# Record gathers and plain row stores in a balanced expert layer, with ranged semaphore clears

### What is the reference?

```python
# x = x + _L1_ffn_ref(_layernorm(x), ...)          the argument is called feat below
norm = layer_norm(feat, ln_g, ln_b)
scores = norm @ centroids.T
sort_by_expert = balanced_assignment(scores)        # every token goes to exactly one expert
routed = feat[sort_by_expert].reshape(E, C, D)
h = layer_norm(routed, ln_g, ln_b)
h = gelu(einsum('ecd,edf->ecf', h, w1) + b1[:, None, :])
h = einsum('ecf,efd->ecd', h, w2) + b2[:, None, :]
out = routed + h
return out.reshape(T, D)[inv].reshape(x.shape)      # back in token order; the caller adds x
```

### Which lines change?

Semaphores are cleared in runs of adjoining numbers, one instruction for each run. The experts' rows are stored to DRAM as records of three rows of 512 bytes (normed, x, feature), so that one gather brings 1536 bytes for each token; GpSimd no longer adds x and feature in the scores block, and VectorE adds them, and b2, in the experts block, ahead of the product's result. The result is then a complete output row and goes out by an indirect store with no add. Gathers run four experts ahead, three before.

```diff
@@ retire
-            for sem in Signal.live:
-                pool.sem_clear(sem)
+            numbers = sorted(sem.num for sem in Signal.live)
+            first = 0
+            for n in range(1, len(numbers) + 1):
+                if n == len(numbers) or numbers[n] != numbers[n - 1] + 1:
+                    pool.sem_clear(range(numbers[first], numbers[n - 1] + 1))
+                    first = n
@@ scores_block
-                        sp.wait_ge(summed.sem, b + 1)
                         store_rows(sp, b)
-            @block.gpsimd
-            def _(pool):
-                for b in range(BATCH):
-                    pool.wait_ge(outer[b % 2].scaled.sem, b // 2 + 1)
-                    nc.gpsimd.tensor_tensor(x[:, seq(b), :], x[:, seq(b), :], feat[:, seq(b), :], ALU.add
-                                            ).then_inc(summed.sem, 1)
@@ balanced_experts_block
-    AHEAD_ROWS = 3
+    AHEAD_ROWS = 4
-        rows = sb("be_rows", [P, E1, SHARE_TILES, CH])
+        rows = sb("be_rows", [P, E1, SHARE_TILES, KINDS, CH])
...
-                        pool.indirect_dma_start(rows[:, e, t, :], None, normed, of(e, t)).then_inc(gathered[e].sem, 16)
-                def add(e):
+                        pool.indirect_dma_start(rows[:, e, t, :, :].rearrange("p k c -> p (k c)"), None, record_rows, of(e, t)
+                                                ).then_inc(gathered[e].sem, 16)
+                def store(e):
                     pool.wait_ge(ot_ready.sem, e + 1)
                     for t in range(SHARE_TILES):
-                        pool.indirect_dma_start(out_rows, of(e, t), o_tm[:, e, t, :], None, compute_op=ALU.add
-                                                ).then_inc(added.sem, 16)
+                        pool.indirect_dma_start(out_rows, of(e, t), o_tm[:, e, t, :], None).then_inc(stored.sem, 16)
...
+                def add_kept(e):
+                    base = o_tm[:, e, :, :]
+                    nc.vector.tensor_tensor(base, rows[:, e, :, 1, :], rows[:, e, :, 2, :], ALU.add
+                                            ).then_inc(based.sem, 1)
+                    dve.wait_ge(based.sem, 2 * e + 1)
+                    nc.vector.tensor_tensor(base, base, b2[:, e, :].unsqueeze(1).broadcast_to([P, SHARE_TILES, CH]),
+                                            ALU.add).then_inc(based.sem, 1)
                 def take_out(e):
+                    dve.wait_ge(based.sem, 2 * e + 2)
                     dve.wait_ge(down_mm.sem, e + 1)
                     nc.vector.tensor_tensor(o_tm[:, e, :, :], ps[:, 6 + e % 2, :].rearrange("p (t c) -> p t c", c=CH),
-                                            b2[:, e, :].unsqueeze(1).broadcast_to([P, SHARE_TILES, CH]), ALU.add
-                                            ).then_inc(ot_ready.sem, 1)
+                                            o_tm[:, e, :, :], ALU.add).then_inc(ot_ready.sem, 1)
...
                     if e + 1 < E1:
                         take_rows(e + 1)
+                        add_kept(e + 1)
                     take_out(e)
@@ program, store_rows
-                sp.dma_start(normed_v[:, seq, :], norm[:, seq, :]).then_inc(kept, 16)
-                sp.dma_start(out[b].rearrange("(t p) c -> p t c", p=P), x[:, seq, :]).then_inc(based, 16)
+                for k, rows in enumerate((norm, x, feat)):
+                    sp.dma_start(records_v[:, seq, k, :], rows[:, seq, :]).then_inc(kept, 16)
```

More of the change, by code:

```diff
@@ L1661, in scores_block @@
         score_sb = [sb(f"sc_s{n}", [E1, SEQ]) for n in range(2)]
-        held, holding, summed = sb("sc_held", [P, 1]), sig("sc_holding"), sig("sc_summed")
+        held, holding = sb("sc_held", [P, 1]), sig("sc_holding")
         n_t, n_ready, score_mm, score_ready = sig("sc_nt"), sig("sc_nr"), sig("sc_mm"), sig("sc_sr")
@@ L2094, in _, with balanced_experts_block @@
                 dve.wait_ge(tokens_ready.sem, 1)
-def balanced_experts_block(nc, tokens, normed, kept, based, w1_in, w2_in, b2_in, out, vecs, m1):
-    AHEAD_ROWS = 3
+KINDS = 3
+def balanced_experts_block(nc, tokens, records, kept, w1_in, w2_in, b2_in, out, vecs, m1):
+    AHEAD_ROWS = 4
     with ExitStack() as ctx:
@@ L2109, in balanced_experts_block @@
         b2 = sb("be_b2", [P, E1, CH])
-        rows = sb("be_rows", [P, E1, SHARE_TILES, CH])
+        rows = sb("be_rows", [P, E1, SHARE_TILES, KINDS, CH])
         h_cm, hidden = sb("be_h", [P, 2, SHARE]), sb("be_hid", [P, HIDS1, SHARE])
         o_tm = sb("be_ot", [P, E1, SHARE_TILES, CH])
-        b_loaded, added = sig("be_bl"), sig("be_ad")
+        b_loaded, stored, based = sig("be_bl"), sig("be_st"), sig("be_bs")
         w_loaded, gathered = [sig(f"be_wl{n}") for n in range(E1)], [sig(f"be_ga{n}") for n in range(E1)]
@@ L2118, in balanced_experts_block @@
         out_rows = out.rearrange("b n c -> (b n) c")
+        record_rows = records.rearrange("n k c -> n (k c)")
         b2_row = b2_in.rearrange("e c -> (e c)").rearrange("(a n) -> a n", a=1).broadcast_to([P, E1 * CH])
@@ L2129, in gather @@
                     for t in range(SHARE_TILES):
-                        pool.indirect_dma_start(rows[:, e, t, :], None, normed, of(e, t)).then_inc(gathered[e].sem, 16)
-                def add(e):
+                        pool.indirect_dma_start(rows[:, e, t, :, :].rearrange("p k c -> p (k c)"), None, record_rows, of(e, t)
+                                                ).then_inc(gathered[e].sem, 16)
+                def store(e):
                     pool.wait_ge(ot_ready.sem, e + 1)
                     for t in range(SHARE_TILES):
-                        pool.indirect_dma_start(out_rows, of(e, t), o_tm[:, e, t, :], None, compute_op=ALU.add
-                                                ).then_inc(added.sem, 16)
-                pool.wait_ge(kept, 16 * BATCH)
+                        pool.indirect_dma_start(out_rows, of(e, t), o_tm[:, e, t, :], None).then_inc(stored.sem, 16)
+                pool.wait_ge(kept, 16 * KINDS * BATCH)
                 for e in range(AHEAD_ROWS):
                     gather(e)
-                pool.wait_ge(based, 16 * BATCH)
                 for e in range(E1):
@@ L2144, in _ @@
                         gather(e + AHEAD_ROWS)
-                    add(e)
-                pool.wait_ge(added.sem, 16 * E1 * SHARE_TILES)
+                    store(e)
+                pool.wait_ge(stored.sem, 16 * E1 * SHARE_TILES)
             @block.sync
@@ L2161, in turn_rows @@
                     for t in range(SHARE_TILES):
-                        last = nc.tensor.transpose(ps[:, e % 2, t * P:(t + 1) * P], rows[:, e, t, :], ident)
+                        last = nc.tensor.transpose(ps[:, e % 2, t * P:(t + 1) * P], rows[:, e, t, 0, :], ident)
                     last.then_inc(rows_t.sem, 1)
@@ L2210, in take_rows @@
                                             ALU.mult, ALU.add).then_inc(h_ready.sem, 1)
+                def add_kept(e):
[5 more added lines that the diff above has]
+                                            ALU.add).then_inc(based.sem, 1)
                 def take_out(e):
+                    dve.wait_ge(based.sem, 2 * e + 2)
                     dve.wait_ge(down_mm.sem, e + 1)
                     nc.vector.tensor_tensor(o_tm[:, e, :, :], ps[:, 6 + e % 2, :].rearrange("p (t c) -> p t c", c=CH),
-                                            b2[:, e, :].unsqueeze(1).broadcast_to([P, SHARE_TILES, CH]), ALU.add
-                                            ).then_inc(ot_ready.sem, 1)
+                                            o_tm[:, e, :, :], ALU.add).then_inc(ot_ready.sem, 1)
                 dve.wait_ge(b_loaded.sem, 16)
                 take_rows(0)
+                add_kept(0)
                 for e in range(E1):
@@ L2277, in program @@
             keys_lo = nc.dram_tensor("keys_lo", [E1, TOKENS], mybir.dt.uint16).ap()
-            normed = nc.dram_tensor("normed", [TOKENS, CH], F32).ap()
+            records = nc.dram_tensor("records", [TOKENS, KINDS, CH], F32).ap()
             feat, norm = sb("feat", [P, TOKENS // P, CH]), sb("norm", [P, TOKENS // P, CH])
@@ L2287, in _ @@
                     sp.wait_ge(m4_loaded.sem, 16)
-            kept, based = nc.alloc_semaphore("kept"), nc.alloc_semaphore("based")
-            normed_v = normed.rearrange("(t p) c -> p t c", p=P)
+            kept = nc.alloc_semaphore("kept")
+            records_v = records.rearrange("(t p) k c -> p t k c", p=P)
             def store_rows(sp, b):
                 seq = slice(b * TILES, (b + 1) * TILES)
-                sp.dma_start(normed_v[:, seq, :], norm[:, seq, :]).then_inc(kept, 16)
-                sp.dma_start(out[b].rearrange("(t p) c -> p t c", p=P), x[:, seq, :]).then_inc(based, 16)
+                for k, rows in enumerate((norm, x, feat)):
+                    sp.dma_start(records_v[:, seq, k, :], rows[:, seq, :]).then_inc(kept, 16)
             def store_last(sp):
@@ L2301, in program @@
             assignment_block(nc, scores, keys_hi, keys_lo, tokens, store_last, m1, m4)
```

(2 more changed lines are left out.)

### What did one profiled run look like?

The page is one execution under the profiler, slowest core; times in us unless marked ns, Lnnn a source line. Parts: engine busy times, 40 slices in busy tenths (PEclk is TensorE's granted clock), DMA queues, the critical chain, the costliest instruction groups (busy, mean ns, idle before and its releaser), DMA issues. The chain is left out here.

```text
span 2352.3 us, 22652 instructions
## 1 busy us (share of the span) xinstructions
PE 1650.6 (70%) x6458; PEld 711.5 (30%) x6458; DVE 1470.5 (63%) x3462; ACT 1397.7 (59%) x2634; POOL 172.1 (7%) x131
## 2 busy tenths in 40 slices
PE   4778599999998344777767777777777765322274
PEld 2333244444443101222223222332232222122243
DVE  6554353535444699877788877887777712568820
ACT  3564243434333397899978999798999944300021
POOL 0000000000001000000000000000000000134367
PEclk9999799999999555566767665676667788555587
DMA  3000255555553101101011010110101010230043
GB/s 135 1 0 0 55 147 145 140 144 142 141 151 99 50 28 38 71 19 69 22 45 62 14 66 21 68 39 24 58 19 66 4 49 4 58 51 0 1 118 35
DMA packets 55069, 141.09 MB, mean 60 GB/s; under 512 B 7696, under 2 KB 22416, under 8 KB 52336
## 3 DMA queue, kind: packets, MB, share of 16 engines
q1 hardware_dynamic: 48160, 134.53, 18.8%
q0 software_dynamic: 5632, 4.20, 1.3%
q10 hardware_dynamic: 1152, 0.92, 0.3%
HBM read 122.18 MB, written 17.43 MB: 59 GB/s over the span
## 5 line engine op out<-in xcount | busy, mean ns | idle before, releaser
L1435 DVE CUSTOM_DVE_ANT_0 sa_lg<-sa_e,sa_lg 128x1024 f32<-128x1024 f32 (+7 forms) x512 | 387.0, 756 | 163.3 <-ACT sa_lg L1347 163.1
L1215 PE MATMUL sa_ps<-sa_k1s,sa_q1s 72*128 72x512 bf16 (+3 forms) x768 | 296.4, 454 | 233.1 <-DVE sa_nmax L1426 195.9
L1337 ACT ACTIVATE sa_e<-sa_e,sa_nmax 128x1024 f32<-128x1024 f32 (+7 forms) x512 | 401.9, 785 | 48.4 <-DVE sa_nmax L1426 48.1
L1426 DVE CUSTOM_DVE_ANT_0 sa_e<-sa_ps,sa_mask 128x1024 f32<-128x1024 f32 (+7 forms) x512 | 385.3, 753 | 37.5 <-PE sa_ps L1215 35.6
L1355 ACT ACTIVATE sa_p<-sa_ps 128x512 f32<-128x512 f32 x576 | 337.5, 603 | 112.2 <-PE sa_ps L1249 58.4
L1347 ACT ACTIVATE sa_lg<-sa_e,sa_sum 128x1024 f32<-128x1024 f32 (+7 forms) x512 | 401.1, 783 | 2.1 <-DVE sa_prod L1435 1.6
L1246 PE MATMUL sa_ps<-sa_q2s,sa_k2s 75*128 75x512 bf16 (+3 forms) x768 | 298.4, 425 | 93.6 <-ACT sa_p L1355 70.0
L863 DVE TENSOR_TENSOR mx_hw<-mx_spread,mx_h 128x512 f32<-128x512 f32 x256 | 176.4, 691 | 251.1 <-ACT mx_h L770 243.0
L770 ACT ACTIVATE mx_h<-mx_ps 128x512 f32<-128x512 f32 (+1 forms) x264 | 156.9, 597 | 285.5 <-PE mx_ps L706 276.6
L706 PE MATMUL mx_ps<-mx_f,m 128*128 128x512 f32 x512 | 263.2, 596 | 1.1 <-ACT mx_h L770 1.1
L719 PE MATMUL mx_ps<-mx_hw,m 128*128 128x512 f32 x512 | 262.0, 594 | 0.7 <-DVE mx_hw L863 0.7
(11 more groups left out here) (317 smaller groups left out, 1873.6 us busy)
## 6 DMA issues: line engine op xcount, KB each, us to landing
mx_spread<-mx_spill SPq DMA_DIRECT2D x256, 256.0 KB, 3.9
sa_q1s<-sa_spill_q SPq DMA_DIRECT2D x96, 96.0 KB
sa_k1s<-sa_spill_k SPq DMA_DIRECT2D x96, 96.0 KB
sa_q2s<-sa_spill_q SPq DMA_DIRECT2D x48, 192.0 KB
sa_k2s<-sa_spill_k SPq DMA_DIRECT2D x48, 192.0 KB
m<-m_in SPq DMA_DIRECT2D x1, 4256.0 KB
be_w<-w_in SPq DMA_DIRECT2D x16, 256.0 KB, 6.3
sa_spill_q<-sa_qp SPq DMA_DIRECT2D x4, 768.0 KB, 13.2
```

Source lines behind the costliest of these rows:

```text
L1215: last = nc.tensor.matmul(out[:, col:col + w], q_ring[:, c % 2, local, i * P:(i + 1) * P], k_ring[:, c % 2, local, col:col + w], start=Tru ...
L1337: nc.scalar.activation(e[:, u % 5, 0:w], e[:, u % 5, 0:w], ACT.Exp, scale=-1.0, bias=nmax[:, b % 2, i, h:h + 1], accum_out=sums[:, b % 2, ...
L1426: nc.vector.tensor_tensor_reduce(out=e[:, u % 5, 0:w], in0=slot_of("unit", u)[:, 0:w], in1=mask_wide[:, SEQ - w:SEQ], scale=1.0, scalar=3. ...
L1435: nc.vector.tensor_tensor_reduce(out=lg[:, u % 2, 0:w], in0=e[:, u % 5, 0:w], in1=lg[:, u % 2, 0:w], scale=1.0, scalar=0.0, op0=ALU.mult, ...
```

### How fast was the old version?

| what | value |
|---|---|
| time, median of 3 runs | 2353.48 us (2353.42 to 2355.28) |
| profiled execution: its own time, its span | 2354.1 us, 2352.3 us |
| GpSimd busy, share of the span | 172.1 us, 7% |
| first gather starts (tile view) | 2242.6 us |
| first four results start on VectorE (timeline) | 2263.73, 2271.78, 2279.83, 2287.88 us |
| last four results start on VectorE (timeline) | 2295.94, 2309.81, 2320.81, 2328.86 us |
| gather on GpSimd, min, median, max | 942, 947, 1184 ns, x32 |
| longest part of the chain from 2180 us on | the output adds, 29.0% of that stretch |

### What was predicted before the run?

GpSimd's issuing bounded the end before; TensorE's 8.05 us between first results was to set the pace after. Clears 12 plus end 15 minus 1 for wider stores gave 26 us less: 2328 us, range 2318 to 2340.

### Faster or slower?

Change in run time: -1.6%.

The changed kernel takes 2319.45 us in the median of four runs (2310.20 to 2322.32), beside 2354.38 us for the kernel before in four runs of the same sessions. The ratio is 0.9839, with a 95% interval of 0.9818 to 0.9859, so the gain is 37.9 us of 2354.38 (33 to 43 us); the two medians lie 34.9 us apart.

What follows compares the result with a forecast made beforehand.

Steps and rivals of the forecast that it cites:

- both stretches that were named: The two semaphore clears, 12 us to gain, and the end of the kernel, 15 us to gain.
- the clears: Gaps after linear attention and the last score store: 6 us of single clears in each, nearly all removed, 12 us gained.
- the end: Experts' end: GpSimd catches up with plain stores, so the stage ends near 2336.5 us against 2352.3 us, 15 us less.
- scores block: Wider record stores run beside scores and assignment and may cost 1 us.
- a store at a gather's cost: Experts' end: a store without the add costs 1.25 us with its issue; if as much as an add, about 2338 us.
- TensorE's pace of 8.05 us: Experts' end: TensorE sets the pace with 8.05 us between first results, putting the last result at 2323 us.
- VectorE's two new adds: Experts block: two more VectorE adds of 0.7 us for each expert fit in its idle time.
- The way to a slower kernel: GpSimd's gather time grows with bytes to 2.85 us, 32 gathers add 61 us, about 2400 us; chance of slower 0.04.

### Why was the prediction wrong in its size?

The forecast was 2328 us, 26 us less than before; 2319.45 us was measured, and the ratio puts the gain at 37.9 us. The range reached down to 2318 us, so it allowed a gain of 35.5 us at most. The direction held, and both stretches that were named gave a gain; one gain was missed altogether, and the clears and the end were sized too small. By stretch, forecast and measured: clears 12 and 14.9 us, end 15 and 17.4 us, scores block -1 and +4.0 us, assignment nothing and 1.2 us.

**The main cause of the gain: GpSimd's issuing at the end.** Before, VectorE started the last expert's result 14.4 us before GpSimd could start the last of its adds, since each of 32 indirect adds took 1.555 us of GpSimd and 0.30 us of issue. A plain indirect store takes 0.972 us, and the time from the first gather to the end fell from 109.7 to 92.3 us, 17.4 us less. With only the add put back in the changed kernel, that stretch took 109.2 us and the kernel 15.8 us more. The forecast had a store at a gather's cost and a gather of 1536 bytes at the cost of one of 512 bytes; both hold (0.972 and 0.946 us).

It had the last result 80.4 us behind the first gather with TensorE's pace of 8.05 us; 79.6 us were measured. It gave this stretch 15.8 us and rounded it to 15; 17.4 us were measured, as the last result came 0.8 us sooner than forecast, and the last store stood 4.8 us behind it and 7.9 us before the end, where 5 and 8.4 us were forecast.

One part of the forecast's reasoning does not hold as said: that the results come at TensorE's pace because the stores are cheaper. With the add put back and the gathers still four experts ahead, the last result also came at 79.6 us, where it had been 86.3 us with the gathers three ahead. What the cheaper store changed is how far GpSimd is behind the last result: 20.7 us with the add put back, 4.8 us without it.

**The step that failed: the removed GpSimd add was taken to be worth nothing, and the block it stood in to lose 1 us.** The add of `x` and `feat` on GpSimd was off the chain, but VectorE's centring beside it (the subtraction of each row's mean, which reads two operands from SBUF) took 2.22 us instead of 1.22 us, in four batches, and VectorE leads that block. Without the add the block is 4.0 us shorter (55.25 to 51.26 us), and the wider record stores cost nothing there. With a GpSimd add of the same size put back on unrelated data, the centring took 2.22 us again and the block up to its third score store 46.9 us, as before, against 43.4 us; with an add of 3.41 us the centring took 3.29 us, each time ending 1.08 us after GpSimd. What was left of it then was the same 1.08 us for an overlap of 1.14 us and of 2.21 us, so VectorE waits for GpSimd to end and does not merely run slower beside it. The Trainium skill says so in its page "SBUF — State Buffer", in "SBUF: two separate sides" and "Who interferes with whom": the port pair that the two engines share is an exclusive lock held for the whole instruction, and a VectorE operation with two SBUF inputs contends for it with a GpSimd operation that reads SBUF, one with a single input, outside VectorE's two-port modes, does not. These traces agree: the reduction beside the same add took 1.22 us with and without it. The rows to see it by were there before the change: one operation of the same shape at 2.22 us in this place and at 1.23 us in another.

**The clears were undersized.** Twice in the program all semaphores are cleared, one by one before and in ranges now. The forecast set 6 us for the single clears in each of the two gaps of 8.55 and 11.2 us, and left 2.5 and 5.2 us to barriers and the store's landing. With ranged clears alone in the kernel before, the gaps are 1.56 and 3.29 us, so the clears cost 7.0 and 7.9 us, 14.9 us in all instead of 12. That is 0.069 us for each clear saved. Their number, 102 and 119, could be counted before; their price is known only from these runs.

**VectorE's two new adds fit in its idle time**, as forecast: TensorE's pace of 8.05 us for an expert is unchanged.

**The way to a slower kernel**, a gather whose GpSimd time grows with its bytes, did not come about: 32 gathers took 32.2 us of GpSimd after and 30.9 us before.

**What stays open.** The assignment stage is 1.2 us shorter, and it is nearly as much shorter (0.9 us) with the ranged clears alone: VectorE's wait for the scores' load is 0.77 instead of 1.90 us there. Why the load lands sooner was not tried. Nor was a plain store with the gathers three experts ahead, so what the fourth gather ahead adds to the 17.4 us at the end is not known. The whole-kernel times spread by 2 to 13 us within a kernel; in the profiles the difference lies in linear attention (its end between 244.7 and 248.5 us) and in the two stages behind it, and up to 1.4 us in the last block (111.1 us from the first gather to the end with the ranged clears alone, against 109.7 us), so parts under 4 us are read from their own stretch here and not from the medians.

### What carries over to other kernels?

When one engine issues all the indirect transfers, write down its issue time for each kind beside the time at which the last result is ready: the distance between the last result and the last transfer is what a cheaper kind of transfer can shorten (from 14.4 to 4.8 us here). What else is won must come from earlier results (here 6.7 us), so look at what holds those up on its own. Before an operation on GpSimd is called free, compare VectorE's two-operand operations beside it with the same shape elsewhere. And single semaphore clears between stages add up: count them. Here one range in place of 102 clears took 7.0 us off a gap of 8.55 us.

### What did the runs show of the hardware beyond that?

An indirect store of 128 rows of 512 bytes with an add kept GpSimd for 1.555 us and landed 3.3 us after its issue, one without kept it for 0.972 us and landed after 2.3 us (medians). For gathers the bytes of a row did not matter to GpSimd (0.947 us at 512, 0.946 at 1536 bytes), only to the landing (2.5 and 3.5 us).

VectorE's new adds seem to hold up GpSimd's issues; no run was made for this, it is read from the times alone. The GpSimd timeline of the changed kernel around the second expert:

```profile
2242.85 0.95 POOL L2130 DMA_INDIRECT be_rows<-records,tokens  x1 [0.30 <-issue]
2244.10 1.22 POOL L2130 DMA_INDIRECT be_rows<-records,tokens  x1 [0.30 <-issue]
...
2258.77 0.95 POOL L2130 DMA_INDIRECT be_rows<-records,tokens  x1 [0.30 <-issue]
2260.02 1.45 POOL L2136 DMA_INDIRECT x_out<-be_ot,tokens  x1 [0.30 <-issue]
```

And VectorE's adds of two SBUF tiles at these times:

```profile
2243.09 0.68 DVE L2213 TENSOR_TENSOR be_ot<-be_rows 128x512 f32<-128x512 f32 x1
2243.81 0.69 DVE L2216 TENSOR_TENSOR be_ot<-be_ot,be_b 128x512 f32<-128x512 f32 x1
...
2259.20 0.68 DVE L2213 TENSOR_TENSOR be_ot<-be_rows 128x512 f32<-128x512 f32 x1
2259.91 0.69 DVE L2216 TENSOR_TENSOR be_ot<-be_ot,be_b 128x512 f32<-128x512 f32 x1
```

The gather at 2242.85 us and the one at 2258.77 us were under way when the first add began, and kept their 0.95 us. The issues at 2244.10 and 2260.02 us began while the second add ran, and took 0.27 and 0.48 us more than their kinds' medians. In both cases that is some 0.1 us less than what the second add still had to run (0.40 and 0.58 us). A longer issue shows once for each of the eight experts, 3.3 us in all, and no other of the 64 issues took over 0.05 us more than its kind's median, but for the very first gather, 1.17 us, beside which VectorE ran nothing. It cost nothing here, since GpSimd still waited 1.36 us for the last result; with the add into the output, where GpSimd is the bound, four such issues, 1.6 us more in all, are part of why the last add started 100.3 us behind the first gather and not at the 97.7 us that 32 gathers of 1.25 us and 31 adds of 1.86 us come to.
